# Gated layer with earlier ternary matrices and a deeper tile pipeline; first queries and second keys in one block

**Trace summary.** How to read it: one execution, slowest core, us unless ns; L and a number is a source line. 1 busy time by engine, 2 the same in 40 slices (tenths; PEclk the granted TensorE clock), 3 DMA queues, 4 the chain that set the end, 5 groups by cost and what they waited for, 6 DMA issues and landing times. The chain is left out here.

```text
span 6528.6 us, 180102 instructions
## 1 busy us (share of the span) xinstructions
PE 5668.4 (87%) x64160; PEld 2228.2 (34%) x64160; DVE 5520.5 (85%) x8987; ACT 4504.5 (69%) x4373; POOL 3787.3 (58%) x4002
## 2 busy tenths in 40 slices
PE   2874999999999999999999999999969487999823
PEld 2651233333233233233233323323344353544412
DVE  4877999999999999899999989999953556777786
ACT  0660499999899899899889989989932012666512
POOL 2331488888888888888888888888820001000031
PEclk7995799999999999999999999999979797999956
DMA  1544101101101001011011011010010078777600
GB/s 60 130 121 129 17 7 27 20 9 27 19 11 25 15 16 25 10 21 23 10 24 20 9 28 18 11 26 15 15 37 1 21 302 198 117 109 114 104 28 12
DMA packets 176565, 315.50 MB, mean 48 GB/s; under 512 B 91731, under 2 KB 137812, under 8 KB 171042
## 3 DMA queue, kind: packets, MB, share of 16 engines
q1 hardware_dynamic: 175656, 303.45, 21.7%
HBM read 192.39 MB, written 113.07 MB: 47 GB/s over the span
## 5 line engine op out<-in xcount | busy, mean ns | idle before, releaser
L1182 DVE TENSOR_REDUCE a_mx<-PS 128x1 f32<-128x512 f32 x6620 | 3985.0, 682 | 212.4 <-PE PS L1066 208.8
L1153 ACT ACTIVATE a_e<-PS,a_sk 126x1024 f32<-126x1024 f32 x3264 | 3633.9, 1114 | 377.9 <-PE PS L1049 128.5
L920 POOL TENSOR_SCALAR a_p<-a_e 126x1024 f16<-126x1024 f32 x3264 | 3418.4, 1047 | 560.0 <-ACT a_e L1153 180.7
L1066 PE MATMUL PS<-a_K,a_Q 48*128 48x512 bf16 (+1 forms) x6884 | 2104.3, 382 | 30.6 <-POOL a_K L885 30.3
L1093 PE MATMUL PS<-a_e,a_sel 126*32 126x256 f32 x26112 | 1988.8, 381 | 29.2 <-issue 29.2
L1049 PE MATMUL PS<-a_Q,a_K 54*128 54x512 bf16 x6528 | 1976.7, 383 | 32.9 <-issue 23.6
L1089 PE MATMUL PS<-a_p,a_V 128*32 128x256 f16 x13056 | 958.2, 283 | 14.8 <-POOL a_p L920 9.9
L1049 PEld LDWEIGHTS PS<-a_Q,a_K 54*128 54x128 bf16 x6528 | 369.3, 94 | 1383.3 <-issue 1320.7
L1089 PEld LDWEIGHTS PS<-a_p,a_V 128*32 128x32 f16 x13056 | 336.5, 93 | 1342.7 <-issue 1253.7
L1093 PEld LDWEIGHTS PS<-a_e,a_sel 126*32 126x32 f32 x26112 | 754.7, 110 | 38.0 <-issue 31.2
L2139 DVE TENSOR_REDUCE b_mx<-PS 128x1 f32<-128x512 f32 x803 | 504.7, 684 | 186.7 <-PE PS L2023 186.7
(11 more groups left out here) (322 smaller groups left out, 3521.2 us busy)
## 6 DMA issues: line engine op xcount, KB each, us to landing
b_K<-d_k SPq DMA_DIRECT2D x210, 200.1 KB, 6.3
a_K<-d_k SPq DMA_DIRECT2D x99, 400.2 KB
d_v<-v1v SPq DMA_DIRECT2D x9, 3328.0 KB, 10.4
b_V<-d_v SPq DMA_DIRECT2D x36, 832.0 KB, 12.3
d_k<-k_T SPq DMA_DIRECT2D x100, 252.0 KB, 4.0
d_k<-k1p SPq DMA_DIRECT2D x54, 400.2 KB, 7.4
a_V<-d_v SPq DMA_DIRECT2D x68, 204.0 KB, 2.7
d_v<-vq SPq DMA_DIRECT2D x17, 803.2 KB
```

The costliest lines, as they stand in the source:

```text
L920: g.tensor_scalar(p[0:rows, kk % RE, :], e[0:rows, kk % RE, :], 1.0, SHIFT, ALU.mult, ALU.add).then_inc(rounded, 1)
L1066: last = pe.matmul(self.PS[:, M_BANK + j % sh.SLOTS, c0:c0 + wd], Qb[M_ROWS, ii % 4, t * P:(t + 1) * P], Kb[M_ROWS, (ii // NC) % 2, k0:k0 ...
L1153: a.activation(e[0:r, kk % RE, :], self.PS[0:r, e_bank(i, s):e_bank(i, s) + 2, :], ACT.Exp, scale=skb[0:r, hb, s:s + 1]).then_inc(exp_done, 1)
L1182: v.tensor_reduce(mx[:, col:col + 1], bank, AX.X, ALU.max).then_inc(max_done, 1)
```

**Starting point.**

| | us |
|---|---|
| time, median of 3 executions | 6537.8 |
| time of the profiled execution | 6530.62 |
| its span | 6528.6 |
| mean granted TensorE clock, share of full speed | 0.923 |
| busy: PE, PEld, DVE, ACT, POOL | 5668.4, 2228.2, 5520.5, 4504.5, 3787.3 |

**Reference program.**

```
x = x + tanh(g_xattn[0]) * xattn0(layernorm(x), ctx)   # Q, K, V fake-quantised to int8; all 2048 queries over all 8*1601 keys
x = x + tanh(g_ffn[0])   * moe(layernorm(x))
x = x + tanh(g_xattn[1]) * xattn1(layernorm(x), ctx)   # kv = ctx @ wkv.T + bkv, per batch 256 queries, 1601 keys
x = x + tanh(g_ffn[1])   * gated(layernorm(x))

def bit_linear(x, w, b):        # in gated: gate, value and out
    s = 127 / max(|x|, axis=-1)             # int8 activations, one scale per token
    x = round(x * s) / s
    g = mean(|w|)                            # one scale per matrix
    w = clip(round(w / g), -1, 1) * g        # ternary weights
    return x @ w.T + b
gated(x) = bit_linear(silu(bit_linear(x, gate)) * bit_linear(x, val), out)
```

**Patch.** The second keys leave their place between the second queries and the second attention, and share one block at the start with setup and first queries. There the bias of the values comes in by a third matmul, ACT takes both the float32 and the first bf16 part of the keys from PSUM and casts the second part, POOL makes the two subtractions (DVE did all four steps before), and DVE does the first queries. Keys and values use two PSUM banks each (before four). The extra copy of batch 0 is a DRAM to DRAM transfer.

```diff
-            self.setup()
-            self.first_queries()
+            self.first_queries_second_keys()
             self.first_keys()
@@
+            self.ternary_tensors(ctx)
             self.second_queries()
-            self.second_keys()
             self.second_attention()
@@ first_queries_second_keys, PE
+                for b in range(NB):
+                    for kind, job in batch_order(b):      # 8 key jobs, 13 value jobs
+                        if kind == "key":
+                            keys(b, *job)
+                        else:
+                            values(b, *job)
+                    if b == 1:
+                        turn_x()
+                    if b == 2:
+                        queries()
+                    if b == 5:
+                        turn_parts()
@@ POOL
+                        g.tensor_tensor(kt[:, j % 2, 0:wd], kf[:, j % 3, 0:wd], kp[:, m, 0, k0:k0 + wd], ALU.subtract).then_inc(k_rest, 1)
+                    g.tensor_tensor(kp[:, m, 2, k0:k0 + wd], kt[:, j % 2, 0:wd], kp[:, m, 1, k0:k0 + wd], ALU.subtract).then_inc(k_low, 1)
@@ ACT
+                    a.activation(kf[:, j % 3, 0:wd], self.PS[:, j % 2, 0:wd], ACT.Identity, bias=bk[:, m:m + 1])
+                    a.activation(kp[:, m, 0, k0:k0 + wd], self.PS[:, j % 2, 0:wd], ACT.Identity, bias=bk[:, m:m + 1]).then_inc(k_taken, 1)
+                    a.activation(kp[:, m, 1, k0:k0 + wd], kt[:, j % 2, 0:wd], ACT.Copy).then_inc(k_mid, 1)
+                    a.activation(vv[0:n, slot, t - t0, :, 0:HD], self.PS[0:n, 2 + j % 2, 0:D]..., ACT.Copy).then_inc(v_taken, 1)
@@ first_keys, POOL
-                g.memset(self.v_raw[96:P, :, :], 0.0).then_inc(zeroed, 1)
@@ second_queries
+                        a.activation(wa[:, :], wf[:, i, :], ACT.Abs, accum_out=self.tern_gw[:, i, 0:1]).then_inc(tern_sums, 1)
...
+                        a.activation(wf[:, i, :], wf[:, i, :], ACT.Identity, bias=self.tern_round[:, 0:1], scale=gw[:, i, 3:4]).then_inc(tern_shifted, 1)
...
+                        a.activation(self.tern[i][:, :], wf[:, i, :], ACT.Sign, bias=self.tern_round[:, 1:2]).then_inc(tern_made, 1)
@@ gated_ffn, block ahead of the tiles
-                        L(v.tensor_reduce(gw[:, i, 0:1], wf[:, i, :], AX.X, ALU.add, apply_absolute_value=True))
-                        a.activation(wf[:, i, :], wf[:, i, :], ACT.Identity, bias=rnd[:, 0:1], scale=gw[:, i, 3:4]).then_inc(shifted, 1)
-                        g.tensor_scalar(wf[:, i, :], wf[:, i, :], ROUND, -1.0, ALU.subtract, ALU.max).then_inc(clipped, 1)
-                        g.tensor_scalar(tern[i][:, :], wf[:, i, :], 1.0, None, ALU.min).then_inc(clipped, 1)
@@ gated_ffn, tiles, PE
-                        if t + 1 < NT:
-                            gv(t + 1)
-                        turn(t)
+                        if t + 2 < NT:
+                            gate_value(t + 2)
                         if t >= 1:
                             back(t - 1)
+                        turn(t)
@@ POOL
-                        g.tensor_tensor(vt[:, t % 2, :], vt[:, t % 2, :], vb[:, :], ALU.add).then_inc(v_ready, 1)
@@ DVE: value bias with the read of PSUM; the two rounding steps go to ACT
+                        v.scalar_tensor_tensor(out=vt[:, t % 3, :], in0=self.PS[:, 2:4, :]..., scalar=st[:, 2, t:t + 1], in1=vb[:, :], op0=ALU.mult, op1=ALU.add)
-                        L(v.tensor_scalar(gt[:, b, :], gt[:, b, :], gs[:, b, 2:3], None, ALU.mult))
-                        L(v.tensor_scalar(hb[:, b, :], gt[:, b, :], ROUND, ROUND, ALU.add, ALU.subtract))
@@ ACT: no read of the value banks any more
+                        a.activation(hy[:, t % 2, :], vt[:, t % 3, :], ACT.Identity, bias=rnd[:, 0:1], scale=gs[:, t % 3, 2:3]).then_inc(h_shifted, 1)
+                        a.activation(hb[:, t % 2, :], hy[:, t % 2, :], ACT.Identity, bias=rnd[:, 1:2]).then_inc(h_ready, 1)
@@ DVE order in a tile
-                            front(t + 1)
-                        back(t)
-                        if t >= 1:
-                            final(t - 1)
+                            front(t + 1)
+                        gated(t)
                         if t >= 2:
...
+                            final(t - 2)
+                        scale(t)
```

More of the change, by code:

```diff
@@ L160, in build @@
             self.gated_ffn()
[L163 to L192, removed]
     def mark(self, ins, sem):
@@ L329, in first_queries @@
[L329 to L362, removed]
+            stats = self.sb(ctx, "q0_stats", [P, NT, 6])
@@ new lines, in first_queries_second_keys @@
+            kf = self.sb(ctx, "k1f", [P, 3, BANK])
+            kt = self.sb(ctx, "k1t", [P, 2, BANK])
+            kp = self.sb(ctx, "k1p", [P, 2, 3, LK], BF16)
+            vv = self.sb(ctx, "v1v", [P, 3, TQ, HEADS, 2 * HD])
+            turned_parts = [(xT if i < 2 else tmp)[:, :, :].rearrange("p a n -> p (a n)").bitcast(BF16).rearrange(
+                "p (i c t) -> p i c t", i=2, c=2)[:, i % 2] for i in range(4)]
+            PART_ORDER = (INT, HI, MID, LO)
+            ld_x, ld_q, ld_w, ld_c = (self.sem(ctx, "x_loaded"), self.sem(ctx, "wq0_loaded"), self.sem(ctx, "wkv1_loaded"),
+                                      [self.sem(ctx, f"c1_loaded{i}") for i in range(2)])
@@ new lines, in first_queries_second_keys, with key_jobs @@
+            k_ps, k_taken, k_rest, k_mid, k_low = (self.sem(ctx, n) for n in ("k1_ps", "k1_taken", "k1_rest", "k1_middle", "k1_low"))
+            v_ps, v_taken = self.sem(ctx, "v1_ps"), self.sem(ctx, "v1_taken")
+            k_stored = [self.sem(ctx, f"k1_stored{m}") for m in range(2)]
+            v_stored = [self.sem(ctx, f"v1_stored{i}") for i in range(3)]
+            spare = self.sem(ctx, "batch_repeated")
+            block = ctx.enter_context(nc.Block())
+            Q_BANK = 4
+            def key_jobs(b):
+                return [(b * KJ + m * NC1 + x, m, k0, wd) for m in range(2) for x, (k0, wd) in enumerate(cuts)]
@@ new lines, in value_rows, with batch_order @@
+            def value_rows(t):
+                return sh.K1LAST if t == KT1 - 1 else P
+            def batch_order(b):
+                done = 0
+                for i, key in enumerate(key_jobs(b)):
+                    yield "key", key
+                    while done * KJ < (i + 1) * KT1:
+                        yield "value", (b * KT1 + done, done)
+                        done += 1
+            STORE_ORDER = (("v", 0), ("v", 1), ("k", 0), ("v", 2), ("v", 3), ("k", 1))
+            SLOTS = 3
@@ new lines, in _, with low @@
+            @block.gpsimd
+            def _(g):
+                g.memset(pick[:, :], 0.0).then_inc(zeroed, 1)
+                g.memset(self.idf[:, :], 0.0).then_inc(zeroed, 1)
+                g.memset(self.idb[:, :], 0.0).then_inc(zeroed, 1)
+                g.memset(self.onesf[:, :], 1.0).then_inc(zeroed, 1)
+                g.wait_ge(zeroed, 4)
+                for i in range(3):
+                    g.memset(pick[32 * i:32 * i + 1, :], 1.0).then_inc(zeroed, 1)
+                    g.wait_ge(zeroed, 5 + i)
+                for i in range(SLOTS):
+                    g.memset(vv[:, i, :, :, :], 1.0).then_inc(ones, 1)
+                for m in (self.idf, self.idb):
+                    g.affine_select(out=m[:, :], in_=m[:, :], compare_op=ALU.not_equal, fill=1.0, base=0,
+                                    pattern=[[-1, P]], channel_multiplier=1).then_inc(made, 1)
+                g.wait_ge(made, 2)
+                g.wait_ge(ones, SLOTS)
+                def low(j, m, k0, wd):
+                    g.wait_ge(k_mid, j + 1)
+                    g.tensor_tensor(kp[:, m, 2, k0:k0 + wd], kt[:, j % 2, 0:wd], kp[:, m, 1, k0:k0 + wd], ALU.subtract).then_inc(k_low, 1)
+                last = None
+                for b in range(NB):
+                    for j, m, k0, wd in key_jobs(b):
+                        g.wait_ge(k_taken, j + 1)
+                        if j >= 2:
+                            g.wait_ge(k_low, j - 1)
+                        g.tensor_tensor(kt[:, j % 2, 0:wd], kf[:, j % 3, 0:wd], kp[:, m, 0, k0:k0 + wd], ALU.subtract).then_inc(k_rest, 1)
+                        if last:
+                            low(*last)
+                        last = (j, m, k0, wd)
+                low(*last)
@@ new lines, in _, with keys, values, turn_x @@
+            @block.tensor
+            def _(pe):
+                def keys(b, j, m, k0, wd):
+                    if j >= 2:
+                        pe.wait_ge(k_taken, j - 1)
+                    for c in range(2):
+                        ins = pe.matmul(self.PS[:, j % 2, 0:wd], W1[:, c, m * P:(m + 1) * P], cT[:, b % 2, c, k0:k0 + wd],
+                                        start=(c == 0), stop=(c == 1))
+                    ins.then_inc(k_ps, 1)
+                def values(b, j, t):
+                    n = value_rows(t)
+                    if j >= 2:
+                        pe.wait_ge(v_taken, j - 1)
+                    for c in range(2):
```

(177 more changed lines are left out.)

399 lines of the change are left out of this document (187 added, 212 removed).

**After the run.**

| | before | after |
|---|---|---|
| time, median of 4 executions, us | 6535.95 (6532.99 to 6538.09) | 6314.19 (6311.41 to 6316.26) |
| span of the profiled execution, us | 6528.6 | 6314.5 |
| mean granted TensorE clock | 0.923 | 0.938 |
| busy PE, DVE, ACT, POOL, us | 5668.4, 5520.5, 4504.5, 3787.3 | 5663.1, 5327.8, 4621.8, 3820.7 |

A forecast was written before the change was run, and what follows sets the result against it. The first attention, most of the span, stays untouched; four successive stretches around it gain 70 + 21 + 50 - 5 + 83 = 219 us, giving 6319 us. Likeliest 6325 us, range 6280 to 6375 us.

The forecast's parts named there:

- the shared block: Setup, first queries and second keys in one block, paced by PE: 275 us against 345 us, a gain of 70 us.
- the earlier ternary matrices: Gated layer ahead of its tiles: about 78 to 28 us, a gain of 50 us; second queries pay about 5 us.
- the shorter memset: First keys: the memset of v_raw held PE behind a 47.7 us idle; without it 21 us go.
- the tiles: 16 gated tiles: 6.4 us of DVE each, about 7.3 us with waits; 131 instead of 214 us, gaining 83 us.
- head and tail: Start and end of the 16 gated tiles, counted within their forecast of about 131 us.
- The step about POOL and the product: Gated tiles: without POOL, DVE's product of gate and value should fall from 2878 to about 1120 ns.
- its largest uncertainty: Shared block: POOL's subtractions slow DVE and themselves; at worst the block takes some 450 us, the kernel about 6577 us.

**Why the prediction was right, and where two of its terms missed.**

The forecast was 6325 us with 6280 to 6375 us; the kernel took 6314.19 us. The largest single cause of the gain is the new order of PE's and DVE's steps in the gated tiles: with it alone put back to that of before, the kernel took 6395.01 us, 80.8 us more, of the 222 us gained. The shared block comes second with 53 to 60 us, then the earlier ternary matrices with 42 us net and the shorter memset with 22 us, both by the traces. Two terms of the forecast sum were mis-sized in opposite directions, the tiles by 23 us too little and the shared block by 17 us too much, and nearly cancelled, so part of the closeness of the total is luck.

**The tiles: forecast 214 to 131 us, a gain of 83 us; measured 217.9 to 111.9 us, 106.0 us.** That DVE would set the pace with some 6.4 us of work a tile was right: its nine instructions of a tile have means that sum to 6.48 us, and the mean period is 6.15 us (part of the last steps falls behind the last gate). What missed is the 0.9 us of waits a tile and the 14 us of head and tail added on top: DVE waits 1.9 us for gates and 4.6 us for output products in all 16 tiles together, where it had waited 29.8 and 44.0 us before. Of the 28 us that the forecast put on top of its 16 times 6.4 us, 8.2 us remained (111.9 - 103.7); the other 4 us of the miss are the 217.9 us of before, which the forecast had as 214.

**What made the tiles faster.** The forecast gave a reason for the work moved between engines and none for the order of the steps: its 0.9 us of waits a tile took for granted that most waits would go. With the old order and the new engines the tiles took 195.4 us, with the new order and the old engines 140.8 us. So the order is worth 77.1 us with the old engines (217.9 - 140.8) and 83.5 us with the new (195.4 - 111.9), the engines 22.5 (217.9 - 195.4) or 28.9 us (140.8 - 111.9). The 77.1 and the 22.5 us also hold two small parts of the change that no run separates, separate signals for gate and value and fewer waits between DVE's own steps. In the old order PE made the output product of a tile only after it had turned the next one, and DVE waited for it in each tile (44.0 us in all before, 76.3 us with only the order undone, 4.6 us after). With only the order undone PE's granted clock in the tiles was also 0.66 to 0.72 and not 0.83 to 0.86 of full speed, and a matmul of the output product took 421 and not 305 ns; that part of the order's worth is not separated.

**The step about POOL and the product held, in mechanism and in size.** It read the DVE product's mean of 2878 ns as slowness beside a busy POOL and forecast 1120 ns without it; 1214 ns was measured. In a tile of the trace before, POOL's addition for the next tile ran from 6409.39 to 6411.73 us and DVE's product from 6409.80 to 6412.81 us: it closes 1.08 us behind POOL, though both of its inputs had been made a period earlier. The last tile's product, with POOL idle, took 1224 ns. So the step had the cause right, POOL, but not the way: the product took its own time behind POOL's instruction and was not slow beside it. An addition on POOL with a result that nobody reads, put into the changed kernel, cost 20.9 us, 1.3 us a tile, nearly all at the one DVE step with two SBUF inputs that fell beside it (484 ns in the mean without, 1678 ns with it). With the old engines in the new order the product took 1216 ns and that last step 1625 ns: the hold moves to the step that meets POOL's instruction.

The Trainium skill, page "SBUF — State Buffer", section "Who interferes with whom", says that a DVE instruction with two SBUF inputs and a GpSimd instruction that reads SBUF exclude each other for a whole instruction, that one with a single SBUF input outside the two-port modes does not contend, and that the order of issue decides who waits. The trace agrees: the step with two SBUF inputs took 1.96 us and closed behind POOL's end, the one with a PSUM and an SBUF input stayed at 0.48 us, and POOL itself took 3.27 us where it issued behind DVE's product.

**The shared block: forecast a gain of 70 us; measured 53.0 us.** The block itself came out near the forecast (275 us forecast, 277.5 measured), though by parts that offset each other. The forecast's parts add up to 268 to 273 us and not 275: 235 to 240 us of PE work, 18 us ahead of it and 15 us of stalls and last stores. Measured were 228.7 us of PE work, 12.6 us ahead of it, and 35.9 us of stalls and end (26.7 + 9.2). The term that missed is what the block replaced: 117 + 228 = 345 us was read off coarse stretches, and the blocks' first instructions give 110.7 + 219.8 = 330.5 us. With the shared block alone undone the kernel took 6374.52 us, 60.3 us more, 52.6 us by the spans. Inside the block PE stalls in two places; the forecast named the first as its largest uncertainty, and the second only as stalls. Between 112 and 143 us DVE's long operations of the first queries hold POOL's short ones, and ACT and PE stand behind POOL. The timeline, DVE and then POOL:

```profile
121.24 5.20 DVE L601 TENSOR_TENSOR xn<-q_parts,q_st 128x4096 f32<-128x4096 bf16 x1
```

```profile
115.18 3.88 POOL L433 TENSOR_TENSOR k1t<-k1f,k1p 128x512 f32<-128x512 f32 x1 [1.42 <-ACT k1p L525]
119.02 3.14 POOL L426 TENSOR_TENSOR k1p<-k1t,k1p 128x512 bf16<-128x512 f32 x1
122.30 4.30 POOL L433 TENSOR_TENSOR k1t<-k1f,k1p 128x65 f32<-128x65 f32 x1
...
144.04 1.16 POOL L433 TENSOR_TENSOR k1t<-k1f,k1p 128x512 f32<-128x512 f32 x1
```

A POOL subtraction of 65 columns takes 4.30 us and ends 0.16 us behind a DVE operation of 5.20 us; the 512-column one at 144.04 us, with DVE idle, takes 1.16 us. ACT lost 21.3 us behind such subtractions. The second place is at 163 us: ACT waits 15.3 us for a store of values to free its buffer, while the copy of batch 0 from DRAM to DRAM is under way. The view of transfers in the first 280 us (count, KB each, median us to landing):

```profile
d_v<-d_v SPq DMA_DIRECT2D x1, 3328.0 KB, 23.2
```

A store of values lands in 7.8 us in the median and the copy in 23.2 us. That this copy delayed the store is argued from their times; no run moved it.

**The shorter memset and the earlier ternary matrices came out in size.** The first keys' block reached its first product in 11.3 instead of 33.4 us, a gain of 22.1 us (21 forecast). The stretch ahead of the tiles fell from 76.6 to 31.3 us, 45.3 us (50 forecast), and the second queries took 3.4 us longer (5 forecast). Here POOL did hold DVE, as the forecast had it: 16 normalising steps took 40.9 us before and 5.3 us after. But the mean of 1722 ns that was cited hides how: the median step took 407 ns, and the longest 7178 ns, the length of one POOL instruction. The timeline before:

```profile
6250.45 40.92 DVE L216 TENSOR_SCALAR xnf<-x,ln_mv_f,ln_st_f 128x256 f32<-128x256 f32 x16
6251.34 7.11 POOL L2291 TENSOR_SCALAR wf<-wf 128x2048 f32<-128x2048 f32 x1 [17.14 <-ACT wf L2284]
6258.54 5.37 POOL L2293 TENSOR_SCALAR tern<-wf 128x2048 bf16<-128x2048 f32 x1
```

No run put back the memset or the place of the ternary matrices alone; their sizes rest on the two traces. Two stretches that the change left nearly as they were took 10.5 us longer in the trace after. From the first keys' first product to the first attention it was 5.5 us (450.0 to 455.5 us); the four experiments' kernels, with the code of the changed kernel there, took 453.2 to 455.2 us, so the difference is clear of their scatter, and it stays unexplained. From there to the second queries it was 5.0 us (4519.7 to 4524.7 us), and there the same four took 4518.7 to 4529.8 us: the difference is within their scatter, and such scatter lies in every size that is taken from two spans.

**What to carry to other kernels.**

Where an engine's instructions of one loop pass sum to far less than the period, look first at which in-order queue makes it wait: ordering PE and DVE so that each product is made a step before DVE asks for it was worth 77 to 84 us of 106, moving work between the engines the other quarter. A duration that the profile calls busy can hold a wait for another engine's instruction: compare the minimum, the median and the maximum of a group and the ends on DVE and POOL before its mean is read as the engine's speed. Take bounds of a stretch from the first instructions of blocks and not from windows.

**What the runs showed of the hardware.**

- DVE steps with two inputs in SBUF, the normalising step and the casts of the first queries exclude POOL's instructions for their whole length, and whichever comes second waits: a DVE step of 256 columns took 7178 ns beside a POOL instruction of 7.12 us, a cast of 4096 columns 3.08 us where the next one took 2.29 us, a POOL subtraction of 65 columns 4.30 us beside a DVE operation of 5.20 us. A DVE step with one input in PSUM and one in SBUF kept its 0.48 us in all tiles, in most of them with POOL's addition beside it, and a DVE reduction of 4096 columns its 4.42 us with a POOL subtraction of 1.16 us inside it.
- Among the steps that can be held, the time of issue decides which one is: an addition of the same size on POOL held the product (2878 ns in the mean instead of 1216) in the kernel before and the last step of the tile (1625 ns instead of 484) with the new order, and was itself held (3.27 instead of 2.34 us) where it issued 0.17 us behind the product.
- The granted clock of the gated tiles rose from 0.60 to 0.67 of full speed before to 0.83 to 0.86 after, that is from mostly 1.2 GHz to mostly 2.4 GHz; PE's waits ahead of the tiles' transposes had fallen from 128.8 to 39.3 us in all. With only the order undone it was 0.66 to 0.72, with only the engines undone 0.66 to 0.74. A matmul of the output product took 420 ns in the mean before and 305 ns after.
